# Two graph layers with expert networks: parameter loads, fills, masks and one normalisation moved

## The edit

Five moves. The 14 parameter transfers go from the SyncE queue, where they stood behind the eighth tile load and waited for the 13th constant, to ScalarE's queue, where they wait for the 8th; one GpSimd fill of a constant comes earlier for that. The two zero fills go from the SyncE queue, inside the loads of pass 1, to GpSimd's queue. VectorE's loop of early tiles starts at unit 5 and does the mask of unit u-1, then the square of unit u-3, then the diagonal of unit u+3. On ScalarE an early tile of pass 0 gets its last exponential and its store directly behind its own inversion, and a tile of pass 1 gets them behind the inversion of the next one. The normalisation of the rows that are routed in pass 3 (`"F", 2`) goes from VectorE to GpSimd.

```diff
@@ -210,6 +210,7 @@
         added = sem("added")
         normed = sem("normed")
         normed_v = sem("normed_v")
+        normed_p = sem("normed_p")
         xtf_v = sem("xtf_v")
         t_mm = sem("t_mm")
         xtf_ready = sem("xtf_ready")
@@ -275,7 +276,8 @@
         BY_V = [("C", 1), ("F", 2)]
         BY_A = [s for s in SEQ if s not in BY_V]
         NORM_A = [("F", 0), ("C", 0)]
-        NORM_V = [s for s in SEQ if s not in NORM_A]
+        NORM_P = [("F", 2)]
+        NORM_V = [s for s in SEQ if s not in NORM_A + NORM_P]
 
         def turned(kind, g, q):
             if (kind, g) in BY_V:
@@ -358,14 +360,6 @@
                 sp.dma_start(ys_d[g % 2][b * SL:(b + 1) * SL, :].rearrange("(p s) d -> p s d", p=P),
                              yb[n % NY][:, :, :]).then_inc(y_sent[n % NY], 16)
 
-            def fill(i):
-                v = xs_d[i].rearrange("(p s) d -> p (s d)", p=P)
-                z = hT[1][:, :, :].rearrange("p c d -> p (c d)")
-                w = NBLK * SL // BK * BK
-                sp.dma_start(v[:, 0:w].rearrange("p (c d) -> p c d", d=BK),
-                             z.unsqueeze(1).to_broadcast([P, w // BK, BK])).then_inc(filled, 16)
-                sp.dma_start(v[:, w:NBLK * SL], z[:, 0:NBLK * SL - w]).then_inc(filled, 16)
-
             def experts(g):
                 bias_load(g, 0)
                 bias_load(g, 1)
@@ -394,13 +388,8 @@
             load_x(4)
             for u in range(4, 8):
                 load_unit(u)
-            sp.wait_ge(consts, 13)
-            for dst, src in params:
-                sp.dma_start(dst, src).then_inc(params_in, 16)
             for u in range(8, 2 * T):
                 load_unit(u)
-                if u in (T + 6, T + 18):
-                    fill((u - T - 6) // 12)
             load_weights(0)
             experts(0)
             experts(1)
@@ -433,12 +422,12 @@
             pool.memset(upper[:, :], 1.0).then_inc(consts, 1)
             pool.memset(ones[:, :], 1.0).then_inc(consts, 1)
             pool.memset(tiny[:, :], TINY).then_inc(consts, 1)
+            pool.memset(Klast, 0.0).then_inc(consts, 1)
             power(CH0[1], CH[1], 1)
             pool.memset(minus2[:, :], -2.0).then_inc(consts, 1)
             pool.memset(euler[:, :], 2.718281828459045).then_inc(consts, 1)
             pool.memset(carry[:, :, :], 1.0).then_inc(consts, 1)
             power(CH0[2], CH[2], 2)
-            pool.memset(Klast, 0.0).then_inc(consts, 1)
             pool.memset(hT[1][:, :, :], 0.0).then_inc(consts, 1)
             pool.wait_ge(consts, 12)
             pool.memset(carry[:, :, 0:1], 0.0).then_inc(consts, 1)
@@ -465,7 +454,7 @@
             def send_rows(g):
                 pool.wait_ge(slots_ready, g + 1)
                 if g < 2:
-                    pool.wait_ge(filled, 32 * (g + 1))
+                    pool.wait_ge(filled, 16 * 4)
                 for k in range(2):
                     for j in range(HT):
                         pool.indirect_dma_start(
@@ -489,8 +478,19 @@
                             in_offset=bass.IndirectOffsetOnAxis(ap=sli[g][:, k, 4 * q + j:4 * q + j + 1], axis=0),
                             bounds_check=NBLK * SL - 1, oob_is_err=False).then_inc(yl_in[n % 2], 16)
 
+            def fill(i):
+                v = xs_d[i].rearrange("(p s) d -> p (s d)", p=P)
+                z = hT[1][:, :, :].rearrange("p c d -> p (c d)")
+                w = NBLK * SL // BK * BK
+                pool.dma_start(v[:, 0:w].rearrange("p (c d) -> p c d", d=BK),
+                             z.unsqueeze(1).to_broadcast([P, w // BK, BK])).then_inc(filled, 16)
+                pool.dma_start(v[:, w:NBLK * SL], z[:, 0:NBLK * SL - w]).then_inc(filled, 16)
+
+            pool.wait_ge(prod, T - 4)
+            fill(0)
             for q in range(NQ):
                 norm_power(FRONT[0], q)
+            fill(1)
             gate_exp(0)
             send_rows(0)
             for q in range(NQ):
@@ -511,8 +511,21 @@
                 norm_power(COMB[1], q - 1)
                 fetch_results(1, q, (1,))
             norm_power(COMB[1], 3)
+            def normalise(g, q):
+                f = FRONT[g]
+                pool.wait_ge(rstd, batch(f, q) + 1)
+                if q == 0:
+                    pool.wait_ge(x_sent, 16 * 2 * HT * g)
+                    pool.wait_ge(t_mm, quad_no("C", 1, NQ - 1) + 1)
+                for j in range(4):
+                    c = column(f, 4 * q + j)
+                    ins = pool.tensor_scalar(XNR[:, 4 * q + j, :], xtile(g, 4 * q + j), mv[:, c, 0:1], rs[:, c:c + 1],
+                                             ALU.subtract, ALU.mult)
+                ins.then_inc(normed_p, 1)
+
             for q in range(NQ):
                 norm_power(FRONT[2], q)
+                normalise(2, q)
             gate_exp(2)
             send_rows(2)
             for q in range(NQ):
@@ -791,8 +804,6 @@
                 dve.wait_ge(rstd, batch(f, q) + 1)
                 if kind == "F" and q == 0:
                     dve.wait_ge(x_sent, 16 * 2 * HT * g)
-                    if g == 2:
-                        dve.wait_ge(t_mm, quad_no("C", 1, NQ - 1) + 1)
                 if kind == "C" and q >= 2:
                     dve.wait_ge(t_mm, quad_no(kind, g, q) - 1)
                 if kind == "C" and q < 2:
@@ -842,9 +853,14 @@
             nc.vector.tensor_tensor(Kx[:, 0:D], Kx[:, 0:D], Klast, ALU.subtract).then_inc(kx_ready, 1)
             nc.vector.tensor_copy(Kx[:, D:D + 1], ident[:, P - 1:P]).then_inc(kx_ready, 1)
             nc.vector.tensor_tensor(brt[1][:, :], brt[1][:, :], gb_bc[:, :], ALU.add).then_inc(kx_ready, 1)
-            for u in range(8, 2 * T):
-                diagonal(u)
-                r = u - 4 - T
+            for u in range(5, 2 * T):
+                if u - 1 in EARLY:
+                    mask(EARLY.index(u - 1))
+                if u - 3 in EARLY:
+                    squared(EARLY.index(u - 3))
+                if u + 3 < 2 * T:
+                    diagonal(u + 3)
+                r = u - T
                 if r == 0:
                     evacuate(0)
                 if r in (2, 3, 4, 5):
@@ -861,12 +877,6 @@
                     place(0)
                     bias_rows(0)
                     gates(0)
-                if u >= 12 and u - 4 in EARLY:
-                    k = EARLY.index(u - 4)
-                    mask(k)
-                    if k:
-                        squared(k - 1)
-            squared(NE - 1)
             evacuate(1)
 
             def experts(g, extra):
@@ -943,8 +953,6 @@
                     if i in (34, 36, 38, 40):
                         add_graph(2, (i - 34) // 2)
                         front_stats(2, (i - 34) // 2)
-                    if i in (35, 37, 39, 41):
-                        normalise("F", 2, (i - 35) // 2)
                     if i in (37, 39, 41, 43):
                         columns_out("F", 2, (i - 37) // 2)
                     if i in (38, 40, 42, 44):
@@ -1065,6 +1073,9 @@
 
             act.preload_act_table_set("natural_log_exp_and_others")
             act.wait_ge(consts, 8)
+            for dst, src in params:
+                act.dma_start(dst, src).then_inc(params_in, 16)
+            act.wait_ge(consts, 9)
             act.wait_ge(params_in, 16 * len(params))
             for u in range(8, 2 * T):
                 r = u - T
@@ -1077,10 +1088,12 @@
                 if u in EARLY:
                     k = EARLY.index(u)
                     invert(k)
-                    if k >= 2:
-                        store_sensitivity(k - 2)
-                    if k:
+                    if u < T:
+                        sensitivity(k)
+                        store_sensitivity(k)
+                    elif EARLY[k - 1] >= T:
                         sensitivity(k - 1)
+                        store_sensitivity(k - 1)
             sensitivity(NE - 1)
             evacuate(1)
             act.preload_act_table_set("gelu_and_others")
@@ -1187,6 +1200,8 @@
                 n = quad_no(kind, g, q)
                 if (kind, g) in NORM_V:
                     pe.wait_ge(normed_v, 4 * NORM_V.index((kind, g)) + q + 1)
+                elif (kind, g) in NORM_P:
+                    pe.wait_ge(normed_p, 4 * NORM_P.index((kind, g)) + q + 1)
                 else:
                     pe.wait_ge(normed, 4 * NORM_A.index((kind, g)) + q + 1)
                 if n:
```

## What the kernel has to compute

```python
x = x + _L0_gnn_ref(_layernorm(x), adj, kernel, bias, beta)   # scale * (adj @ x + beta * x) @ kernel + bias
x = x + _L0_ffn_ref(_layernorm(x)[None], ...)                 # top 2 of 8 experts, gelu
x = x + _L1_gnn_ref(_layernorm(x), adj, W, B)                 # see below
x = x + _L1_ffn_ref(_layernorm(x)[None], ...)                 # top 2 of 8 experts, relu

def sensitivity(r, mu, sigma):
    return jnp.exp(-(1.0 / r - 1.0 / mu) ** 2 / (2.0 * sigma * sigma))
weights = jnp.where(dist_matrix < 1.0, sensitivity(dist_matrix, 1.0, 0.5), 0.0)
return weights @ (z @ W + B)
```

## Where the time went without the edit

| what | value |
|---|---|
| median of 3 runs | 924.88 us (924.71 to 927.72) |
| profiled execution, its time | 924.62 us |
| its span | 922.9 us |
| TensorE busy | 722.6 us (78%) |
| VectorE busy | 521.9 us (57%) |
| ScalarE busy | 497.2 us (54%) |
| GpSimd busy | 387.8 us (42%) |
| matmuls of the units (line 1159) | 468.6 us, 1024 records |

### Its profile

The page is one execution under the profiler, slowest core; times in us unless marked ns, Lnnn a source line. Parts: engine busy times, 40 slices in busy tenths (PEclk is TensorE's granted clock), DMA queues, the critical chain, the costliest instruction groups (busy, mean ns, idle before and its releaser), DMA issues.

```text
span 922.9 us, 10064 instructions
## 1 busy us (share of the span) xinstructions
PE 722.6 (78%) x2720; PEld 430.7 (47%) x2720; DVE 521.9 (57%) x1050; ACT 497.2 (54%) x481; POOL 387.8 (42%) x311
## 2 busy tenths in 40 slices
PE   6899996579998882599869999789898888269700
PEld 2344443334446872488334444344343687158600
DVE  5344456348734450267779898899976345015411
ACT  0046655626854551145699898989799344023200
POOL 3100000014881057744869700130588205775275
PEclk9999998679999996699979999989999899669955
DMA  9699999576574454486856978647821255447622
GB/s 356 257 424 419 426 420 424 239 276 220 179 268 139 138 171 141 119 223 191 320 172 212 323 249 276 214 143 250 302 74 37 88 164 170 132 122 231 213 63 74
DMA packets 86663, 204.42 MB, mean 222 GB/s; under 512 B 13779, under 2 KB 61650, under 8 KB 70226
## 3 DMA queue, kind: packets, MB, share of 16 engines
q1 hardware_dynamic: 63586, 163.40, 50.1%
q10 hardware_dynamic: 14832, 23.60, 7.3%
q0 software_dynamic: 8192, 16.79, 5.7%
HBM read 163.63 MB, written 40.11 MB: 221 GB/s over the span
## 4 chain that ended last, share of the span: by engine, by line
PE 40%; POOL 14%; DVE 11%; issue 11%; ACT 9%; DMA 9%; SPq 5%; POOLq 1%; ACTq 0%; DVEq 0%
PE bank L1159 24%; POOL AG L487 8%; PE bank L1262 6%; POOL xs_d L471 5%; PE bank L1274 4%; ACT slot L1010 3%; DVE slot L581 3%; DMA xb<-xs_d 3%; ACT slot L1012 3%; ACT slot L1024 2%; DMA slot<-in_adj_t 2%; DVE slot L586 2%; SPq L399 2%; PE bank L1243 2%; PE bank L1210 2%
## 5 line engine op out<-in xcount | busy, mean ns | idle before, releaser
L1159 PE MATMUL bank<-slot,XS 128*128 128x512 f32 x1024 | 468.6, 616 | 21.3 <-DVE slot L569 9.2
L1159 PEld LDWEIGHTS bank<-slot,XS 128*128 128x128 f32 x1024 | 199.7, 199 | 266.2 <-issue 238.8
L1010 ACT ACTIVATE slot<-slot,tiny 128x2048 f32<-128x2048 f32 x64 | 127.6, 1994 | 149.1 <-DVE slot L581 149.1
L471 POOL DMA_INDIRECT xs_d<-XNR,sli x128 | 167.1, 1305 | 66.1 <-issue 45.7
L487 POOL DMA_INDIRECT AG<-ys_d,sli x128 | 160.6, 1255 | 69.4 <-issue 37.4
L581 DVE SCALAR_TENSOR_TENSOR slot<-slot 128x2048 f32<-128x2048 f32 x64 | 146.2, 2285 | 74.9 <-PE bank L1159 71.7
L430 POOL TENSOR_TENSOR rs<-ve,nhalf 128x4 f32<-128x4 f32 (+1 forms) x29 | 45.8, 1579 | 304.3 <-DVE ve L537 304.2
L586 DVE SCALAR_TENSOR_TENSOR slot<-slot 128x2048 f32<-128x2048 f32 x64 | 146.3, 2286 | 24.7 <-ACT slot L1012 24.7
L1038 ACT ACTIVATE hT<-bank,b1s 128x256 f32<-128x256 f32 x184 | 77.1, 470 | 152.7 <-PE bank L1262 152.7
L1024 ACT ACTIVATE slot<-slot,minus 128x2048 f32<-128x2048 f32 x64 | 127.2, 1987 | 0.9 <-DVE slot L586 0.9
L1012 ACT ACTIVATE slot<-slot 128x2048 f32<-128x2048 f32 x64 | 122.3, 1911 | 2.0
(11 more groups left out here) (102 smaller groups left out, 349.1 us busy)
## 6 DMA issues: line engine op xcount, KB each, us to landing
slot<-in_adj_t SPq DMA_DIRECT2D x104, 1024.0 KB, 6.1
xb<-xs_d ACTq DMA_DIRECT2D x92, 128.0 KB, 3.3
ys_d<-yb SPq DMA_DIRECT2D x92, 128.0 KB
sens_d<-slot ACTq DMA_DIRECT2D x11, 1024.0 KB, 9.3
slot<-sens_d SPq DMA_DIRECT2D x11, 1024.0 KB, 4.8
w1x<-in_w1a SPq DMA_DIRECT2D x46, 128.0 KB, 3.2
w1x<-in_w1b SPq DMA_DIRECT2D x46, 128.0 KB, 2.7
xs_d<-hT SPq DMA_DIRECT2D x2, 2816.0 KB, 15.4
```

The lines of the kernel that those rows point to most:

```text
L471: pool.indirect_dma_start(out=xs_d[g % 2], out_offset=bass.IndirectOffsetOnAxis(ap=sli[g][:, k, j:j + 1], axis=0), in_=XNR[:, j, :], in_of ...
L1010: nc.scalar.activation(v, v, ACT.Ln, bias=tiny[:, :]).then_inc(logged, 1)
L1159: ins = nc.tensor.matmul(bank[:, 4 * (p % 2) + b, :], XS[:, t, :], slots[s][:, b * BK:(b + 1) * BK], start=i == 0, stop=i == T - 1)
```

## Forecast, written ahead of the run

The prediction took TensorE to bound the first product whenever its tiles are there, and ScalarE nearly to bound the second. Its terms, 2 + 10 + 2 + 3 = 17 us gained, gave 908 us, range 896 to 919.

## Timing with the edit

Run time went up by 3.7%.

The changed kernel takes 959.9 us (median of 4 runs, 959.3 to 960.3) against 925.3 us for the kernel before: a ratio of 1.037, 95% interval 1.035 to 1.039.

The account below looks back on a forecast made before the run.

Parts of the forecast that it names:

- The parameters: First product: sending parameters on ScalarE's queue removes the load queue's 9.1 us stop; with what follows, 2 us gained.
- The masks and stores: First product: earlier stores remove most of the load queue's 66.9 us of waits; 10 us gained, plus 2 us of slow clock.
- the 16.8 us: First product: TensorE's idle time at 140 to 180 us, of which the prediction counted 10 us as gone.
- The fills: First product: a fill holds the load queue 8.0 us on the chain ending last; it leaves this queue, without its own term.
- The normalisation: Second product: VectorE gives up four normalisations of 1.11 us on the chain, which GpSimd can take; 3 us gained.
- The rival in the forecast: First routing: GpSimd's fills delay reciprocal roots and gates, holding VectorE and TensorE some 15 us each; 935 us; slower 0.07.

## Looking back

### Why the prediction was wrong

Forecast were 908 us, 17 us less; measured were 35 us more. The sum had four terms, and no term came as forecast.

**The parameters: forecast 2 us gained, and they are the main cause of the loss.** The step was that the load queue's stop goes if ScalarE's queue sends the parameters. The stop went: the DMA engines are full at 30 to 40 us. But the step never asked when the parameters would land, with 22 tile loads of 1 MB ahead of them and beside them where there had been 8. Two small issues on ScalarE's queue took 15.7 and 39.3 us, the second until the loads ran dry. VectorE, which in program order needs the last parameter before the ninth unit's diagonal, stood 39.9 us, and TensorE with it: its long run of units began at 74.1 us in place of 41.8. With the parameters alone put back the kernel took 939.0 us for 959.9. With the parameters left on ScalarE's queue, but the ninth tile load held until they had landed, it took 939.2 us: what delays them is the loads in flight and not the queue. The row that should have warned was there before: on the SyncE queue one parameter of 512 bytes took 11.1 us to issue behind eight tile loads (duration in ns, min/median/max, then first and last start).

```profile
L399 SPq DMA_DIRECT2D Kx<-in_bias x1: 11143/11143/11143, 17.7 to 17.7; - x1
```

The Trainium skill, in "DMA: Bandwidth & Descriptors", section "Issuing engines are not separate DMA queues", says that DMAs started on several engines at once only save "the time on the sequencer it takes to initiate the DMA, which is usually small relative to the DMA itself". The trace agrees that the other queue gave no way past the loads. It differs on "usually small": 39.3 us of issue for 64 KB.

**The masks and stores: forecast 10 us and 2 us of clock, measured nothing.** The step was to read the load queue's 66.9 us of waiting for stored tiles as time that TensorE loses. With the new order alone these waits (67.6 us up to 250 us) fell to 16.9 us and the kernel took 924.8 us, as before; TensorE's clock at 140 to 180 us stayed at 0.83 and 0.74. The queue's waits left the DMA engines hardly idle: in the kernel before they moved 415 to 427 GB/s from 40 to 160 us. What TensorE itself waited for (us in total, times, longest), in the kernel before from 40 to 213 us and with the new order alone from 40 to 215 us:

```profile
PE bank L1210 <- DVE lg L626: 9.6, 2, 5.0
PE bank L1178 <- DVE X L605: 9.0, 2, 7.2
PE bank L1201 <- ACT xTf L1002: 6.7, 1, 6.7
PE bank L1159 <- DMA slot<-in_adj_t: 2.1, 1, 2.1
```

```profile
PE bank L1228 <- DVE lg L640: 9.1, 2, 4.8
PE bank L1219 <- ACT xTf L1015: 7.2, 1, 7.2
PE bank L1194 <- DVE X L619: 5.8, 1, 5.8
PE bank L1194 <- ACT AG L990: 1.9, 1, 1.9
PE bank L1175 <- DMA slot<-in_adj_t: 1.9, 1, 1.9
```

Apart from the wait for a tile load in the last line of each, these are steps of the routing on VectorE and ScalarE: 25.3 us before, 24.0 us with the new order. Part of the 9.0 us did come from a store: the chain before ran from a store of 10.1 us over the fill to a tile that landed at 144.2 us. With the new order no tile load lies on that stretch of the chain, but it comes to the same addition of rows (X) at 144.63 us against 144.66, now over a tile's mask, inversion, last exponential and ScalarE's copy (AG) behind them. A second path was as long. What remains is read from the trace as program order: VectorE's copy of the logits (lg), for which a step of the routing waits, stands behind a mask of 2.3 and a square of 2.2 us, and the mask waits for the unit just multiplied. No run changes that order. The forecast named these stalls as what remains, and then left only 6.8 of the 16.8 us to them.

**The fills: forecast nothing, and in the changed kernel nothing, but 8 us with the parameters and the normalisation put back.** The step, the same bytes at about the same time, forgot the order. In the load queue a fill stands behind the loads issued before it. From GpSimd it shares the DMA engines with them at once, in a stretch when they are full (425 GB/s) and a late tile holds TensorE. With masks, stores and fills changed the kernel took 932.7 us, with the fills back in the load queue 924.8, and with GpSimd's first fill moved behind the first routing's roots 922.5. Under the whole change this cost is hidden: with the fills alone put back it took 960.5 us. That is also why the parameters delay the ninth unit by 32 us and cost only 21: without the fills on GpSimd it would be some 29 us, an estimate from 960.5 against 939.0 less 7.9.

**The normalisation: forecast 3 us gained, measured some 4 to 6 us lost.** The step was that GpSimd has little to do and can take it, with no duration for the operation on GpSimd. Sixteen tiles took 0.78 to 5.0 us each, against 0.34 us on VectorE. TensorE stood 7.0 us before the first four, and the routing behind it ran late. With the parameters put back, the kernel took 939.0 us with GpSimd's normalisation and 932.7 without. Here too a row of the kernel before could have warned: GpSimd's root over four columns, 1.0 us at the start, took three times as long in this stretch (start us, us, engine, line, what).

```profile
591.06 2.97 POOL L430 TENSOR_TENSOR rs<-ve,nhalf 128x4 f32<-128x4 f32 x1 [53.95 <-DVE ve L537]
```

The spread is read as contention with VectorE. The timeline of the changed kernel, GpSimd and VectorE (start us, us, engine, line, what):

```profile
620.56 2.98 POOL L419 TENSOR_TENSOR rs<-ve,nhalf 128x4 f32<-128x4 f32 x1 [53.95 <-DVE ve L550]
623.64 8.20 POOL L522 TENSOR_SCALAR XNR<-X,mv,rs 128x128 f32<-128x128 f32 x4
631.81 1.03 POOL L419 TENSOR_TENSOR rs<-ve,nhalf 128x4 f32<-128x4 f32 x1
```

```profile
620.38 2.28 DVE L594 SCALAR_TENSOR_TENSOR slot<-slot 128x2048 f32<-128x2048 f32 x1
622.59 2.28 DVE L599 SCALAR_TENSOR_TENSOR slot<-slot 128x2048 f32<-128x2048 f32 x1
```

The same root over four columns takes 1.03 us when VectorE is free of masks and squares and 2.98 us when it starts behind a mask. "SBUF — State Buffer" of the Trainium skill, section "SBUF: two separate sides", calls the interface that VectorE and GpSimd share "an exclusive lock": the one that starts first has it for its whole instruction, if the VectorE operation has two inputs in SBUF and GpSimd's reads SBUF. The trace agrees: the mask has two such inputs, and GpSimd's root ends 0.9 us after the mask does, about the time that it takes alone. No run takes the masks away from beside GpSimd, so this part stands on the trace alone.

**The rival in the forecast** was that GpSimd's fills hold the roots and gates behind them. GpSimd spends 1.9 us at most on a fill, and the first one was over 31.9 us before the roots behind it began; it cost through the DMA engines instead. That the 935 us forecast for this case lie near the 932.7 us measured with masks, stores and fills alone is chance.

From one kernel to the next the medians fall by 20.9 us (parameters put back), 6.3 (normalisation) and 7.9 (fills), and the masks and stores that are left differ by -0.2 us from the kernel before. That these make 34.9 us is no test, as they are steps from one median to the next; put back in another order the parts would be others, as the fills show.

### What to carry to other kernels

A second queue need not be a way past a saturated one: before moving small transfers beside large loads, ask what is in flight when they are issued and who waits for the last of them, and issue them ahead of the loads or hold the loads. Do not count a queue's wait as lost time: look at the DMA share during the wait, at what the consuming engine itself waits for, and whether a second path to the same step is as long. An idle GpSimd is not a free VectorE: price the operation by a row of GpSimd running beside VectorE's two-input work.

### What the runs showed of the hardware

- An issue of a 64 KB transfer held ScalarE's queue 39.3 us with 22 loads of 1 MB issued on the SyncE queue; with eight the same issue took 7.4 us. With the one before it that makes 55.0 and 24.0 us. Once the loads had ended, an issue took 0.45 us; the first two, early in the loads, took 0.5 us each as well.
- A fill of 3.0 MB issued by GpSimd, with the engines already full at 424 GB/s, took 30 us to land, and tile loads in that stretch took 35 us; they took 28 us when the fill came 53 us later.
- A normalisation of 128 x 128 float32 took 0.78 us on GpSimd at its fastest and 5.0 us at its slowest, against 0.34 us on VectorE.
